# Another order of work, table loads, end fills and weight split in the MoE routing loop of a two-layer kernel

### What is the reference?

```python
h = _layernorm(x) * (1 + cb) + sb
shared = silu(h @ sg_w.T) * (h @ su_w.T) @ sd_w.T
probs = sigmoid(h @ router_w.T + routing_bias)            # 8 experts
topk_p, topk_idx = top_k(probs, 2); topk_p /= sum(topk_p)
w = zeros((T, 8)).at[arange(T)[:, None], topk_idx].add(topk_p)
g, u = einsum('th,eih->tei', h, wg), einsum('th,eih->tei', h, wu)
routed = einsum('te,teh->th', w, einsum('tei,ehi->teh', silu(g) * u, wd))
x = x + gb * (shared + routed)
```

### What was edited?

On TensorE, ScalarE and VectorE the pieces of a turn are put in another order, and the first three tiles are interleaved. An explicit load of the table set that has both Ln and Exp stands behind the last cast of the shared expert. The last four turns are written out, without the pieces that belong to tiles past the sixteenth. Only the shared expert's weights are split ahead of the loop; those of the eight routed experts are split behind the last turns, by ScalarE and VectorE. The plan and the end fills move into the block of the loop, and an end fill is one transfer of whole rows of 130 numbers, where two transfers (128 and 2 numbers of each row) stood. Some buffers are halved or reused.

```diff
-PAD = 8
+PAD = 6
...
-            T.zeros = plan_sb("zeros_b", [P, SUB, P])
-            T.tails = plan_sb("tails", [P, 2 * NEXP, SUB, 2])
+            T.tails = plan_sb("tails", [P, NEXP, SUB, ROWW])
+            T.ends_e = plan_sb("ends_e", [P, NEXP, SUB, 2])
+            T.cnt = plan_sb("cnt_b", [P, NEXP])
+            T.more = plan_sb("more", [P, NEXP, NT])
+            T.nb = plan_sb("nb", [P, NEXP])
+            T.cum3 = plan_sb("cum3", [P, NEXP, NEXP])
+            T.cum = plan_sb("cum", [P, NEXP])
+            T.past = plan_sb("past", [P, WORK + 4, NEXP])
+            T.ej, T.skip, T.rj, T.part = [plan_sb(n, [P, WORK + 4]) for n in ("ej", "skip_b", "rj", "part_b")]
             T.spill = plan_sb("spill", [P, 2 * NEXP, SUB], I32)
             T.cleared = plan.enter_context(nc.semaphore("b_cleared"))
-            dispatch(nc, w, S, rows_in, raw, W, base, T)
-            plan_blocks(nc, S, rows_in, base, ends, block_e, block_r, T)
+            dispatch(nc, w, S, rows_in, raw, W, base, ends, block_e, block_r, T)
...
-        number = sb("number", [P, (NT + 4) * SUB, 2], mybir.dt.int32)
-        slots = sb("slots", [P, (NT + 4) * SUB, 2])
+        number = sb("number", [P, NT * SUB, 2], mybir.dt.int32)
+        slots = sb("slots", [P, NT * SUB, 2])
...
+                    nc.gpsimd.sem_clear(S.spent)
+                    nc.gpsimd.iota(number[:], pattern=[[2 * P, NT * SUB], [1, 2]], base=0, channel_multiplier=2)
...
-                        nc.scalar.copy(W[:, :, i, 0, :, :], t[:]).then_inc(high_w, 1)
+                        nc.scalar.copy(W[:, NEXP, i, 0, :, :], t[:, NEXP, :, :]).then_inc(high_w, 1)
                 @block.vector
                 def _(dve):
                     for i, t in enumerate(raw):
                         dve.wait_ge(high_w, i + 1)
-                        nc.vector.tensor_tensor(W[:, :, i, 1, :, :], t[:], W[:, :, i, 0, :, :], ALU.subtract)
+                        nc.vector.tensor_tensor(W[:, NEXP, i, 1, :, :], t[:, NEXP, :, :], W[:, NEXP, i, 0, :, :],
+                                                ALU.subtract)
...
+        LAST = NT - 4
+
+        def there(t):
+
+            return not isinstance(t, int) or t < NT
+
+        def tail(engine, queue, e):
+            end = engine.value_load(ends[0:1, e:e + 1], min_val=e * CAP, max_val=e * CAP + TOK)
+            queue.dma_start(rows_in[ds(end, MT), :].rearrange("(s p) c -> p s c", p=P), T.tails[:, e, :, :]
+                            ).then_inc(T.cleared, 16)
...
-                for t in range(3):
-                    centered(t, first=(t == 0))
-                    var(t)
-                    if t < 2:
-                        token_rows(t, t, first=(t == 0))
-                        for h in range(2):
-                            up(t, t, h, first=(t == 0 and h == 0))
-                    if t == 1:
-                        down(0, 0, first=True)
+                centered(0, first=True)
+                var(0)
+                centered(1)
+                token_rows(0, 0, first=True)
+                var(1)
+                centered(2)
+                token_rows(1, 1)
+                var(2)
+                counts(0, 0)
+                up(0, 0, 0, first=True)
+                up(0, 0, 1)
+                up(1, 1, 0)
+                down(0, 0, first=True)
+                up(1, 1, 1)
                 centered(3)
                 var(3)
-                counts(0, 0)
-                with nc.tensor.Fori(0, NT // 2) as j:
-                    for par in range(2):
-                        n = j * 2 + par
+
+                def turn(n, par):
+                    if there(n + 2):
+                        token_rows(n + 2, par)
                         up(n + 2, par, 0)
+                    if there(n + 1):
                         down(n + 1, 1 - par)
-                        token_rows(n + 2, par)
+                    if there(n + 2):
                         up(n + 2, par, 1)
+                    if there(n + 1):
+                        counts(n + 1, 1 - par)
+                    if there(n + 4):
                         centered(n + 4)
                         var(n + 4)
-                        counts(n + 1, 1 - par)
+
+                with nc.tensor.Fori(0, LAST // 2) as j:
+                    for par in range(2):
+                        turn(j * 2 + par, par)
+                for n in range(LAST, NT):
+                    turn(n, n % 2)
...
+                    nc.scalar.activation(rstd[:], psM[:, 0, :], ACT.Ln, bias=S.eps[:, 0:1]).then_inc(lnv_done, 1)
                     act.wait_ge(lnv_done, t + 1)
-                    nc.scalar.activation(rstd[:], lnv[:], ACT.Exp, scale=-0.5).then_inc(rstd_done, 1)
+                    nc.scalar.activation(rstd[:], rstd[:], ACT.Exp, scale=-0.5).then_inc(rstd_done, 1)
...
-                def shared_half(t, par):
+                    nc.scalar.copy(th[:, par, h, :], tt[:]).then_inc(th_done, 1)
+
+                def shared_half(t, par, between):
                     for h in range(2):
                         silu(t, h)
+                        if h == 1 and between:
+                            high_part(t + 1, 1 - par)
                         product_high(t, par, h)
                 nc.scalar.preload_act_table_set("natural_log_exp_and_others")
-                for t in range(3):
-                    square(t)
-                    inv_std(t)
-                    high_part(t, t % 2)
-                    if t < 2:
-                        row_copy(t, t, None)
-                        exp_logits(t)
-                        shared_half(t, t)
+                square(0)
+                inv_std(0)
+                square(1)
+                high_part(0, 0)
+                row_copy(0, 0, None)
+                inv_std(1)
+                exp_logits(0)
+                square(2)
+                high_part(1, 1)
+                row_copy(1, 1, None)
+                inv_std(2)
+                exp_logits(1)
+                shared_half(0, 0, False)
+                shared_half(1, 1, True)
+                nc.scalar.preload_act_table_set("natural_log_exp_and_others")
                 square(3)
                 inv_std(3)
-                def turn(t, u, sends):
-                    shared_half(t, u % 2)
-                    high_part(t + 1, (u + 1) % 2)
-                    square(t + 2)
-                    row_copy(t, u, sends)
-                    inv_std(t + 2)
-                    exp_logits(t)
+                def turn(n, u, sends):
+                    if there(n + 2):
+                        row_copy(n + 2, (u + 2) % 4, sends)
+                        shared_half(n + 2, u % 2, there(n + 3))
+                        nc.scalar.preload_act_table_set("natural_log_exp_and_others")
+                    if there(n + 4):
+                        square(n + 4)
+                        inv_std(n + 4)
+                    if there(n + 2):
+                        exp_logits(n + 2)
                 for u in range(4):
-                    turn(u + 2, (u + 2) % 4, 1 if u >= 2 else None)
-                with nc.scalar.Fori(1, NT // 4) as j:
+                with nc.scalar.Fori(1, LAST // 4) as j:
                     for u in range(4):
-                        turn(j * 4 + u + 2, (u + 2) % 4, j + (u + 2) // 4)
+                        turn(j * 4 + u, u, j + (u + 2) // 4)
+                for u in range(4):
+                    turn(LAST + u, u, LAST // 4 + (u + 2) // 4)
+                for i, t in enumerate(raw):
+                    nc.scalar.copy(W[:, 0:NEXP, i, 0, :, :], t[:, 0:NEXP, :, :]).then_inc(wh_done, 1)
+                act.wait_ge(tails_done, 1)
+                act.wait_ge(ends_done, 1)
+                for e in range(1, NEXP, 2):
+                    tail(nc.scalar, act, e)
             @block.sync
             def _(sp):
                 sp.wait_ge(tails_done, 1)
                 for n in range(NEXP):
                     here = rows_in[EMPTY + n * MT:EMPTY + (n + 1) * MT, :].rearrange("(s p) c -> p s c", p=P)
-                    sp.dma_start(here[:, :, 0:P], T.zeros[:]).then_inc(T.cleared, 16)
-                    sp.dma_start(here[:, :, P:], T.tails[:, NEXP + n, :, :]).then_inc(T.cleared, 16)
+                    sp.dma_start(here[:, :, 0:P], T.tails[:, n, :, 0:P]).then_inc(T.cleared, 16)
+                    sp.dma_start(here[:, :, P:], T.ends_e[:, n, :, :]).then_inc(T.cleared, 16)
+                sp.wait_ge(ends_done, 1)
+                for e in range(0, NEXP, 2):
+                    tail(nc.sync, sp, e)
+                sp.wait_ge(T.cleared, 16 * 3 * NEXP)
...
+                    nc.vector.tensor_tensor(h, psX[:, 0, :], rstd[:], ALU.mult).then_inc(xn_done, 1)
                     dve.wait_ge(xn_done, t + 1)
-                    if not first and not early:
-                        dve.wait_ge(tok_done, t - 1)
                     for s in range(SPT):
-                        cols = slice(s * SEQ, (s + 1) * SEQ)
```

(158 more changed lines are left out.)

27 lines of the change are left out of this document (12 added, 15 removed).

### Where does the old version spend its time?

The page is one execution under the profiler, slowest core; times in us unless marked ns, Lnnn a source line. Parts: engine busy times, 40 slices in busy tenths (PEclk is TensorE's granted clock), DMA queues, the critical chain, the costliest instruction groups (busy, mean ns, idle before and its releaser), DMA issues. The chain is left out here.

```text
span 2229.1 us, 36383 instructions
## 1 busy us (share of the span) xinstructions
PE 1800.9 (81%) x10881; PEld 1099.6 (49%) x10881; DVE 1469.6 (66%) x2879; ACT 1319.1 (59%) x2171; POOL 722.3 (32%) x825
## 2 busy tenths in 40 slices
PE   5799999999999997476763899964888888888777
PEld 4566666666666664244442777761333333333222
DVE  3455555555555553466674677732999999999878
ACT  2355544555545554566663677714777777777688
POOL 0122211222112222245552477723333333333212
PEclk8799999999999999677776999985999999999999
DMA  6222222222222221301114333350000000000001
GB/s 211 62 62 62 67 64 67 64 59 68 64 67 65 59 66 25 39 29 37 33 35 64 87 95 95 94 166 7 1 1 1 1 0 1 1 1 1 0 28 47
DMA packets 128572, 111.16 MB, mean 50 GB/s; under 512 B 30449, under 2 KB 120625, under 8 KB 127793
## 3 DMA queue, kind: packets, MB, share of 16 engines
q1 hardware_dynamic: 112672, 88.04, 16.7%
q0 software_dynamic: 9216, 19.02, 2.5%
q10 hardware_dynamic: 6608, 3.36, 0.9%
HBM read 31.51 MB, written 28.51 MB: 27 GB/s over the span
## 5 line engine op out<-in xcount | busy, mean ns | idle before, releaser
L559 POOL TENSOR_SCALAR_AFFINE_SELECT prob<-prob 128x512 f32<-128x512 f32 x256 | 165.1, 645 | 705.3 <-ACT prob L507 705.3
L507 ACT ACTIVATE prob<-psT 128x768 f32<-128x768 f32 x256 | 207.7, 811 | 271.4 <-PE psT L348 271.3
L600 DVE TENSOR_REDUCE mx<-psS 128x2 f32<-128x512 f32 x256 | 176.9, 691 | 242.1 <-PE psS L333 242.1
L2040 DVE TENSOR_TENSOR_SCAN K_s<-A_s,psD_s 128x514 f32<-128x514 f32 x262 | 319.3, 1219 | 23.9 <-ACT A_s L1888 22.0
L1768 PE MATMUL psY_s<-M_s,diag 128*128 128x512 f32 x520 | 268.3, 597 | 0.0
L331 PE MATMUL psS<-lat,Q 128*128 128x256 f32 x512 | 196.9, 385 | 40.1 <-DVE mx L602 33.4
L1754 PE MATMUL psC_s<-Ch,sel_s 128*128 128x512 f32 x262 | 148.8, 569 | 87.9 <-DVE M_s L2048 83.4
L1301 POOL DMA_INDIRECT rows_out<-yr_b,slot_b x160 | 165.2, 1033 | 105.7 <-DVE yr_b L1439 55.5
L1030 POOL DMA_INDIRECT rows_in<-HT_m,idx_m x128 | 132.4, 1034 | 160.3 <-issue 89.4
L1888 ACT ACTIVATE A_s<-dtx,negA 128x512 f32<-128x512 f32 x264 | 181.5, 713 | 0.2
L1754 PEld LDWEIGHTS psC_s<-Ch,sel_s 128*128 128x128 f32 x262 | 49.7, 190 | 264.1 <-DVE M_s L2048 259.2
(11 more groups left out here) (375 smaller groups left out, 4443.5 us busy)
## 6 DMA issues: line engine op xcount, KB each, us to landing
Q<-Qh SPq DMA_DIRECT2D x512, 64.0 KB, 2.1
Q<-Ql SPq DMA_DIRECT2D x256, 64.0 KB, 2.1
rows_b<-rows_in SPq DMA_DIRECT2D x44, 260.0 KB, 2.9
routed<-rows_out SPq DMA_DIRECT2D x16, 512.0 KB, 4.9
out<-X SPq DMA_DIRECT2D x16, 256.0 KB, 2.0
X<-in_x SPq DMA_DIRECT2D x1, 3584.0 KB, 16.4
rows_in<-zeros_b SPq DMA_DIRECT2D x12, 256.0 KB, 7.0
rows_out<-yr_b,slot_b POOLq DMA_INDIRECT x160, 2.4
```

The source lines that it names most:

```text
L507: nc.scalar.activation(prob[:, p % 4, :], psT[:, 0:768], ACT.Exp).then_inc(exp_done, 1)
L559: nc.gpsimd.affine_select(out=near, in_=near, compare_op=ALU.is_ge, fill=zero, base=0, pattern=[[0, 2], [0, 2], [1, P]], channel_multiplier=-1
L600: nc.vector.tensor_reduce(mx[:, 1, 2 * p:2 * p + 2], psS[:, :].rearrange("p (h q) -> p h q", h=2)[:, :, 0:SEQ], AX, ALU.max)
L2040: nc.vector.tensor_tensor_scan(K[:, k % 4, :, :].rearrange("p s t -> p (s t)"), A[:, k % ADEEP, :, :].rearrange("p s t -> p (s t)"), steps ...
```

### What were the times without the change?

| what | value |
|---|---|
| time, median of 3 | 2227.34 us |
| profiled execution, its own time | 2230.91 us |
| profiled execution, its span | 2229.1 us |
| busy share PE / DVE / ACT / POOL | 81% / 66% / 59% / 32% |
| first weight cast of the MoE half | 891.27 us from the start |
| first placement of the loop | 952.14 us |
| first instruction of the expert blocks | 1222.22 us |

### What happened to the run time?

The edit saved 3.3% of the run time.

The kernel after takes 2156.35 us (median of four runs, 2151.76 to 2158.95), beside 2227.65 us for the kernel before; the ratio is 0.9672 with a 95% interval of 0.9653 to 0.9691. The change is 71 us faster, 17 us more than forecast. The profiled execution took 2156.09 us, with a span of 2154.3 us.

The account below looks back on a forecast made before the run. No engine was taken as full; a ring of waits through TensorE, ScalarE and VectorE sets the routing loop's turn. Savings of 7 + 10 + 6 + 28 + 3 = 54 us gave 2174 us, range 2156 to 2193 us.

Parts of the forecast that it names:

- the two ends of the routing loop: Before and behind the MoE routing loop: 7 us and 10 us saved before it, 28 us less behind it.
- the front: Ahead of the loop: splitting only a ninth of the weights saves 7 us, interleaving three tiles about 10 us.
- the kind of gain behind the loop: Behind the loop: last turns cut, and fills, plan and split run beside the sends, 28 us less.
- the term for the loop itself: Turns of the routing loop: an estimated 0.4 us gained in each of 14 turns, 6 us.
- the new ring: Loop turn: serial waits from logarithm through ranking, products, table load and square to variance, about 14.1 or 15.1 us by clock.
- loop jumps: Routing loop: with entries and loop jumps, an inner turn of 14.81 us was said to cost about 15.4 us.
- 15 + 36 us: Behind the loop, old kernel: 36 us from the last tile's sends to 1222.22; with the 15, replaced for 28 us less.
- The rival: Loop turn 4 us longer, 19.5 us instead of 15.4, eating all the gain: about 2230 to 2235 us; slower 0.03.

### Why was the prediction right in direction and too small?

The time fell from 2227.6 to 2156.35 us, and the forecast was 2174 us, with the gain put mostly at the two ends of the routing loop. The direction, the front and the kind of gain behind the loop were right. The step that failed is the size of the term for the loop itself: "So the loop gains little: an estimated 0.4 us in each of 14 turns, 6 us." It was 1.55 us in each of 13 turns, 20 us. The forecast for the part behind the loop was 6 us too large, and that hid some of the shortfall: luck.

**The main cause of the measured time.** Work that stood in series now runs side by side, in three places of about equal weight: 22.2 us are gained up to the first placement (the point where VectorE has worked out where the rows of a tile go), 20.1 us in the 13 turns behind it, and 26.9 us from the fourteenth placement to the expert blocks. The part that the forecast missed is the turn, and its gain comes from the order of work, not from fewer table loads. In the old order the first up projection, the down projection and the row turns on TensorE took 5.1 to 6.1 us, by the clock, between the arrival of a tile's input and the second up projection, and ranking, 3.9 us on VectorE, came afterwards on the same ring of waits. In the new order these three pieces run beside the inverse deviation and the ranking, off the ring; variance, Ln, Exp, a table load and the square have come onto it. The distance of two placements went from 15.41 to 13.86 us. With ranking alone put behind the first product, and all else as in the kernel after, it was 17.75 us and the kernel took 2213.9 us: VectorE then idled for 6.3 us ahead of each first product, waiting for TensorE and the Silu. With the new order but all three table loads per tile, it was 13.85 us and the kernel took 2160.3 us. With the old order and one load fewer, it was 15.37 us and the kernel took 2225.4 us. What TensorE's and ScalarE's new orders bring each alone was not run.

**The ring was found, its length was not.** The prediction named the new ring in the right order, with ranking, both products and the table load ahead of the square in it, and summed 14.1 us at the higher clock and 15.1 us at the lower. Turns of 13.43 and 14.43 us stand for the two, 0.7 us shorter each (single turns ranged from 13.10 to 14.43 us); half of that is ranking, taken as 4.2 us and measured as 3.9. It then added time for loop jumps, by comparing a single old turn of 14.81 us with the old mean of 15.4 us. That was misread: the old turns alternate between 14.85 and 15.86 us, and in the longer one TensorE's down projection ran at the lower clock (0.63 us for a matmul of 512 columns, 0.39 in the other). The turn that was looked at was the short one. A new turn of 14.6 us plus jumps set against 15.4 gave 0.4 us; 13.86 against 15.41 gives 1.55. So about 0.7 of the 1.15 us that were missing per turn lie in the ring's length, and 0.4 in the loop jumps.

**The clock.** The mean granted clock over the 13 turns was 0.73 of full speed before and 0.85 after; the windows, with busy time of each engine (us), and behind them the clock, the DMA share and GB/s:

```profile
953.00:1168.00 215.00, 149.08 (x531) 92.48 (x529) 146.42 (x484) 138.56 (x210) 116.07 (x112) 0.73 0.11 35
```

```profile
928.00:1107.00 179.00, 124.22 (x492) 83.44 (x492) 135.71 (x450) 113.16 (x182) 103.43 (x104) 0.85 0.12 39
```

VectorE is busy for 76% of the stretch instead of 68%. How much of the 1.55 us is the higher clock and how much the waits alone was not separated, and it may be most of it. An estimate: the first up projection of the old order, on the ring, took 2.7 us at the lower clock in long and short turns alike (1060.47 to 1063.19), and the same piece takes 1.5 us at the higher clock in the new kernel (1042.70 to 1044.19). At the higher clock the shorter old turn, 14.85 us, would be about 13.6 us, against the 13.43 us of a new one. By this, much of what the new order gains is that less of TensorE's work, which the lower clock lengthens, is left on the ring. No run held the clock fixed.

**The table loads.** "The other load between Ln and Exp moves ahead of the square" was right, and right about its meaning: it stays on the ring. Moved behind the square, beside the variance, it cost next to nothing, and the kernel took 2138.2 us with 12.40 us a turn. Within the turns none of the gain was measured to come from the number of loads; ahead of the loop some of it may, as follows.

**Ahead of the loop.** The split of one ninth of the weights instead of all saved 6.8 us, 7 were forecast. With all weights split ahead again, this stretch was 11.4 us as before. The three interleaved tiles saved 15.4 us where 10 were forecast. Between the split and the first placement there are eight table loads before and three after, because the Silus of two tiles now stand together. Six in place of eight, in the old order and with the first one behind the square, brought the first placement 3.4 us nearer to the start of the block. How the 15.4 us divide between loads and interleaving was not run.

**Behind the loop.** 28 us were forecast from the fifteenth placement on, 21.9 came. The sum took two tiles of sends as 20 us and 3 us of draining, where it saw 15 + 36 us before. But the way from the fifteenth placement to the end of the last send hardly changed: 27.8 us before, 27.4 after. In the new kernel it has 2.7 us from the placement to the first send, a gap between two sends of 1.79 us where it is 0.30 as a rule, and 3 us by which three sends were stretched beside the weight split; the kernel before waited 3.0 us for the last tile instead. The gain lies behind the last send: 26.1 us before, 4.6 after. The timeline of the kernel before has the ends written here, behind the work for a tile that does not exist:

```profile
1200.72 0.17 DVE L1199 CAST ends_m<-base_m 128x8 int32<-128x8 f32 x1 [1.61 <-PEq L856]
```

Most of it is the overlap of fills, plan and split with the sends, as was forecast: with these held back until all sends had landed, the kernel took 2169.0 us, the blocks began 17.2 us behind the last send, and the stretch from the last placement grew by 9.6 us, the sends being 3 us faster. The other 8.9 us (26.1 less 17.2) are there without overlap: the ends are written 1.6 us behind the last send instead of 4.6, and from there it is 15.6 us to the blocks instead of 21.5, with one transfer of whole rows per fill instead of two. That the transfers bring these 6 us was not run alone. The turn ahead of the fifteenth placement, without work for tiles past the end, gave 5 us instead of 3.

**The rival** was a turn 4 us longer, from ranking on the ring and a low clock, with 2230 to 2235 us. It did not come: ranking is on the new ring, but most of TensorE's pieces run beside it, and the mean clock rose. A turn of its kind comes when ranking is put behind the first product, in series with TensorE's pieces: 17.75 us at a mean clock of 0.76, 2.3 us longer than in the kernel before, and 2213.9 us for the kernel.

### What carries over to other kernels?

Where a loop is a ring of waits over several engines, write the ring down for the old and for the new order, from one instruction to the same one of the next turn, and look for long pieces of two engines that stand in series and need not: here that was worth more than fewer instructions. Taking a table load of 1.28 us from an engine off the ring brought nothing in the loop, and the same 1.28 us moved beside a wait on the ring brought 18 us in the whole kernel. Measure a turn over many turns: turns can alternate with the granted clock, here by 1.0 us, and a single one misleads.

### What did the runs show of the hardware?

A subtraction of two operands in SBUF on VectorE held up GpSimd. A send of 0.97 us took 2.14, 1.90 and 1.90 us beside three subtractions of 2.28 us each (128 x 2048), and 0.97 us again in the two kernels that had none beside the sends. Ahead of the loop, a cast of 44 numbers per partition on GpSimd took 2.54 us beside such subtractions and 0.22 us without them. The Trainium skill, GPSIMD Engine Reference, section 1. Specifications, says that GpSimd shares its SBUF interfaces with VectorE and contends with VectorE instructions that have two SBUF inputs; the trace agrees.

A table load of 1.28 us had no cost in the turns of the old order (15.37 us without it, 15.41 with it): the inverse deviation was ready at 1077.4 us and used at 1084.3 us. In the new order one load moved from ahead of the square to behind it made a turn 1.46 us shorter.

The gap of 1.79 us between the first and the second send of the fifteenth tile came at the same place in all eight kernels, the kernel before included (1.78 to 1.88 us), with and without weight casts beside it. Its cause was not looked for.
